# The gate's second product moved from VectorE to GpSimd, with a ScalarE copy out of PSUM, in a fused attention and feed-forward layer

### Which function is being tuned?

```python
def attention(x):                                   # x: 8 x 512 x 256
    q, k, v = rope(x @ Wq.T), rope(x @ Wk.T), x @ Wv.T    # 2*16 maps, width 8; 16 heads, width 16
    o1, o2 = softmax(q1 @ k1.T * scale) @ v, softmax(q2 @ k2.T * scale) @ v
    attn = o1 - lam * o2
    return (attn * rsqrt(mean(attn ** 2) + eps) * gamma * (1 - LAMBDA_INIT)) @ Wo.T

def feed_forward(x):                                # hidden width 682
    h1, h3 = x @ ternary(w1).T, x @ ternary(w3).T
    return (silu(h1) * h3) @ ternary(w2).T

x = x + attention(layernorm(x))
x = x + feed_forward(layernorm(x))
```

### What does the change do?

The product with B moves from VectorE to GpSimd. ScalarE first copies B out of PSUM into a buffer `linear`, scaled by 0.125; that copy releases B's bank (semaphore `b_used`). GpSimd multiplies `gate` and `linear` in SBUF into `g` (`gated`). `gate` and `linear` have two buffers each. The cast to the high half comes two slots later than before, and so does GpSimd's subtraction. The table of jobs puts the last blocks earlier: A of blocks 4 and 5 at slots 51 and 55 (before 53 and 59), B of blocks 3, 4 and 5 at 49, 53 and 57 (before 51, 55 and 61). In each slot TensorE's pair of row scores still comes first. The counts of `post_ready` (jobs made) and `post_used` (jobs read) are now apart, since B counts in the first alone.

```diff
-A_AT = (35, 39, 43, 47, 53, 59)
-B_AT = (37, 41, 45, 51, 55, 61)
+A_AT = (35, 39, 43, 47, 51, 55)
+B_AT = (37, 41, 45, 49, 53, 57)
...
-        gate = sb("gate", [HB, T], F32)
+        gate = sb("gate", [HB, 2, T], F32)
+        linear = sb("linear", [HB, 2, T], F32)
...
+            if name == "B":
+                return b_used, NB * b + n + 1
...
+            def copy_linear(b, m):
+                act.wait_ge(post_ready, NREADY * b + POST_READY["B", m] + 1)
+                wait(act, gated, NB * b + m - 1)
+                act.activation(linear[:, m % 2, :], job_bank("B", m, b)[0:HB, :], ACT.Copy, scale=0.125).then_inc(b_used, 1)
+
             def g_high(b, m):
-                act.wait_ge(post_used, NPOST * b + POST_USED["B", m] + 1)
+                act.wait_ge(gated, NB * b + m + 1)
                 act.copy(gT[:, 0, m, :], g[:, m % 2, :]).then_inc(ghi_done, 1)
...
+                        elif name == "B":
+                            copy_linear(i - 1, n)
...
-                    for cat, name, n in jobs_at(t - 1, i):
+                    for cat, name, n in jobs_at(t - 3, i):
                         if name == "B" and post:
                             g_high(i - 1, n)
...
             def gate_a(b, m):
-                dve.wait_ge(post_used, NPOST * b + POST_USED["A", m])
                 dve.wait_ge(tanh_done, NB * b + m + 1)
-                dve.scalar_tensor_tensor(out=gate[:, :], in0=th[:, m % 2, :], scalar=1.0,
+                wait(dve, gated, NB * b + m - 1)
+                dve.scalar_tensor_tensor(out=gate[:, m % 2, :], in0=th[:, m % 2, :], scalar=1.0,
                                          in1=job_bank("A", m, b)[0:HB, :], op0=ALU.add,
                                          op1=ALU.mult).then_inc(post_used, 1)
-
-            def gate_b(b, m):
-                dve.wait_ge(post_used, NPOST * b + POST_USED["A", m] + 1)
-                dve.wait_ge(post_ready, NPOST * b + POST_USED["B", m] + 1)
-                wait(dve, glo_done, NB * b + max(m - 1, 0))
-                dve.scalar_tensor_tensor(out=g[:, m % 2, :], in0=gate[:, :], scalar=0.125,
-                                         in1=job_bank("B", m, b)[0:HB, :], op0=ALU.mult,
-                                         op1=ALU.mult).then_inc(post_used, 1)
...
-                        for cat, name, n in jobs_at(t - 1, i):
-                            if name == "B":
-                                gate_b(i - 1, n)
...
+            def gate_linear(b, m):
+                pool.wait_ge(post_used, NPOST * b + POST_USED["A", m] + 1)
+                pool.wait_ge(b_used, NB * b + m + 1)
+                if m == 0:
+                    pool.wait_ge(pre_ready, NPRE * min(b + 2, B - 1) + 2)
+                wait(pool, ghi_done, NB * b + m - 1)
+                wait(pool, glo_done, NB * b + m - 1)
+                pool.tensor_tensor(g[:, m % 2, :], gate[:, m % 2, :], linear[:, m % 2, :], ALU.mult).then_inc(gated, 1)
...
                     for cat, name, n in jobs_at(t - 2, i):
+                        if name == "B" and post:
+                            gate_linear(i - 1, n)
+                    for cat, name, n in jobs_at(t - 4, i):
                         if name == "B" and post:
                             g_low(i - 1, n)
```

More of the change, by code:

```diff
@@ L125 @@
 POST_USED = ({("AT", n): n for n in range(2)} | {("OP", n): 2 + n for n in range(2)} | {("X2T", n): 4 + n for n in range(2)}
-             | {("A", m): 6 + 2 * m for m in range(NB)} | {("B", m): 7 + 2 * m for m in range(NB)})
-NPRE, NPOST = len(PRE_USED), len(POST_USED)
+             | {("A", m): 6 + m for m in range(NB)})
+POST_READY = POST_USED | {("A", m): 6 + 2 * m for m in range(NB)} | {("B", m): 7 + 2 * m for m in range(NB)}
+NPRE, NPOST, NREADY = len(PRE_USED), len(POST_USED), len(POST_READY)
 def job_batch(cat, name, k, i):
@@ L286, in build @@
         tanh_done = sem("tanh_done")
+        b_used = sem("b_used")
+        gated = sem("gated")
         ghi_done = sem("ghi_done")
@@ L475, in take_bank @@
                     if job >= 5:
-                        pe.wait_ge(post_used, NPOST * b + POST_USED["AB"[(job - 5) % 2], (job - 5) // 2] + 1)
+                        pe.wait_ge(*job_used("AB"[(job - 5) % 2], (job - 5) // 2, b))
                     return job_bank(name, n, b)
@@ L693, in copy_attnT @@
             def copy_attnT(b, c):
-                act.wait_ge(post_ready, NPOST * b + POST_USED["AT", c] + 1)
+                act.wait_ge(post_ready, NREADY * b + POST_READY["AT", c] + 1)
                 act.copy(attn_parts[:, 0, c, :], d_bank[BANK["AT", c]][:, :]).then_inc(attn_high, 1)
             def x2_high(b, c):
-                act.wait_ge(post_ready, NPOST * b + POST_USED["X2T", c] + 1)
+                act.wait_ge(post_ready, NREADY * b + POST_READY["X2T", c] + 1)
                 act.copy(x2T[:, 0, c, :], job_bank("X2T", c, b)[:, :]).then_inc(x2h_done, 1)
             def tanh(b, m):
-                act.wait_ge(post_ready, NPOST * b + POST_USED["A", m] + 1)
+                act.wait_ge(post_ready, NREADY * b + POST_READY["A", m] + 1)
                 if m >= 2:
@@ L828, in residual @@
             def residual(b, h):
-                dve.wait_ge(post_ready, NPOST * b + POST_USED["OP", h] + 1)
+                dve.wait_ge(post_ready, NREADY * b + POST_READY["OP", h] + 1)
                 if h == 0:
@@ L1129, in out_normalise @@
                 if q == 0:
-                    wait(pool, post_ready, NPOST * (b - 1) + POST_USED["AT", 1] + 1)
+                    wait(pool, post_ready, NREADY * (b - 1) + POST_READY["AT", 1] + 1)
                 pool.wait_ge(o_rms_done, 8 * b + q + 1)
```

### What did one profiled run look like?

One profiled execution on the slowest core, in us unless ns is written; L12 is line 12 of the kernel. 1 busy time (PEld: TensorE's weight loads), 2 busy tenths in 40 slices (PEclk: granted clock), 3 DMA queues, 4 the chain that ended last, 5 costly groups with the idle time before them and its releaser, 6 DMA issues. The chain is left out here.

```text
span 1038.9 us, 18247 instructions
## 1 busy us (share of the span) xinstructions
PE 907.7 (87%) x6150; PEld 334.3 (32%) x6150; DVE 874.6 (84%) x1658; ACT 729.9 (70%) x1379; POOL 605.2 (58%) x1110
## 2 busy tenths in 40 slices
PE   4289988889998899989998899989999899989957
PEld 2112222233342333433342333433343333333334
DVE  4997788889988899889988999889987999899224
ACT  2116787778877788678877788678867888778703
POOL 1103854587556855586657854686657855355642
PEclk9656799999999999999999999999999999999978
DMA  5310121102020112002020112002020111000000
GB/s 185 119 44 2 40 75 42 32 32 73 22 62 23 62 52 73 21 32 72 22 83 22 43 52 73 22 32 73 22 82 32 37 48 52 22 3 2 21 21 21
DMA packets 41918, 47.93 MB, mean 46 GB/s; under 512 B 3894, under 2 KB 34402, under 8 KB 41826
## 3 DMA queue, kind: packets, MB, share of 16 engines
q1 hardware_dynamic: 41826, 46.76, 14.1%
HBM read 29.45 MB, written 17.30 MB: 45 GB/s over the span
## 5 line engine op out<-in xcount | busy, mean ns | idle before, releaser
L777 DVE TENSOR_REDUCE row_max<-s 128x1 f32<-128x512 f32 x1024 | 649.4, 682 | 59.3 <-PE s L507 56.2
L647 ACT ACTIVATE probs<-st 128x512 f32<-128x512 f32 x1024 | 556.3, 598 | 150.0 <-PE st L495 143.0
L507 PE MATMUL s<-k_stack,q_stack 32*128 32x512 f16 x1024 | 263.1, 400 | 46.0 <-DVE row_max L777 44.4
L495 PE MATMUL st<-q_stack,k_stack 32*128 32x512 f16 x1024 | 274.2, 394 | 6.7 <-ACT probs L647 0.4
L518 PE MATMUL o_bank<-probs,v_sb 128*17 128x512 f32 x2048 | 277.9, 616 | 0.7 <-ACT o_sb L670 0.7
L507 PEld LDWEIGHTS s<-k_stack,q_stack 32*128 32x128 f16 x1024 | 62.4, 91 | 321.3 <-DVE row_max L777 240.6
L1124 POOL TENSOR_TENSOR o_rms<-o_ms,minus_half 128x8 f32<-128x8 f32 x64 | 106.5, 1663 | 5.0
L1139 POOL TENSOR_TENSOR gT<-x1n,gT 114x512 f16<-114x512 f32 x48 | 55.6, 1158 | 74.4 <-ACT gT L710 74.4
L1105 POOL TENSOR_SCALAR o_mul<-o_scaled,neg_lam 128x128 f32<-128x128 f32 x64 | 39.1, 611 | 99.9 <-DVE o_scaled L803 99.8
L576 PE MATMUL d<-x2T,t 128*114 128x512 f16 x336 | 89.5, 389 | 6.3 <-DVE x2T L840 6.3
L495 PEld LDWEIGHTS st<-q_stack,k_stack 32*128 32x128 f16 x1024 | 70.4, 91 | 69.9 <-ACT probs L647 61.2
(11 more groups left out here) (133 smaller groups left out, 1037.6 us busy)
## 6 DMA issues: line engine op xcount, KB each, us to landing
q_stack<-stack_q SPq DMA_DIRECT2D x64, 128.0 KB, 2.2
k_stack<-stack_k SPq DMA_DIRECT2D x64, 128.0 KB, 2.3
x_pre<-in_x SPq DMA_DIRECT2D x8, 512.0 KB, 4.0
stack_q<-parts SPq DMA_DIRECT2D x8, 512.0 KB, 2.7
stack_k<-parts SPq DMA_DIRECT2D x8, 512.0 KB, 3.2
q_stack<-max_rows SPq DMA_DIRECT2D x256, 2.0 KB
x_res<-in_x SPq DMA_DIRECT2D x8, 512.0 KB, 3.9
out<-x SPq DMA_DIRECT2D x8, 512.0 KB, 2.9
```

Of the source, the lines that this page charges most:

```text
L495: pe.matmul(st_bank[j][:, :], k_stack[rows, q, chunk * P:chunk * P + P], q_stack[rows, q, :], start=True, stop=True).then_inc(st_ready, 1)
L507: pe.matmul(s_bank[S_BANKS[n]][:, :], q_stack[rows, q, tile * P:tile * P + P], k_stack[rows, q, :], start=True, stop=True).then_inc(s_read ...
L647: act.activation(probs[:, q % 2, chunk, 2 * pair + j, :], st_bank[j][:, :], ACT.Exp, scale=exp_unit).then_inc(exp_done, 1)
L777: dve.tensor_reduce(row_max[:, q % 2, m // 2, max_slot(m, j):max_slot(m, j) + 1], s_bank[S_BANKS[16 * q + 2 * m + j]][:, :], AX.X, ALU.max ...
```

### What were the times without the change?

| | before |
|---|---|
| median of 3 runs | 1040.19 us (1038.65 to 1042.39) |
| the profiled execution | 1040.77 us, span 1038.9 us |
| PE (TensorE) busy | 907.7 us, 87% |
| DVE (VectorE) busy | 874.6 us, 84% |
| ACT (ScalarE) busy | 729.9 us, 70% |
| POOL (GpSimd) busy | 605.2 us, 58% |

### What did the forecast say?

VectorE was taken to set the pace in slots 35 to 63, the limit passing to ScalarE after the change. 1040 - 9.5 + 5 = 1035.5 us; predicted 1035 us, between 1023 and 1047.

### Faster or slower?

The kernel needs nearly the same time, 0.48% more.

The changed kernel takes 1046.0 us (median of 20 runs, 1040.15 to 1052.91) against 1040.2 us (20 runs, 1036.56 to 1043.33): ratio 1.0048, interval 1.0033 to 1.0063. It is about 5 us slower; the forecast was 5 us faster.

A forecast was written before the change was run, and what follows sets the result against it.

The forecast's parts named there:

- 9.5 us won in seven batches: Slots 35 to 63: 0.45 us kept per eight-slot stretch, times 21 (three stretches a batch, seven batches), about 9.5 us.
- 5 us lost behind them: After the seven batches: end of the last batch about 4 us later, extra copies in the batch before about 1 us.
- the mechanism of the end: Last batch: six blocks need about 2.4 us each on GpSimd, 1.73 us before; last subtraction ends about 4 us later.
- VectorE sets the pace: Slots 35 to 63: VectorE's 14.0 us of work fills eight slots of 13.61 us; TensorE's next row scores wait for it.
- ScalarE becomes the limit: Eight slots: two more copies bring ScalarE to about 13.3 us, so only 0.3 to 0.7 of 1.36 us is kept.
- one stretch was taken three times: Slots 35 to 63: 0.45 us from the one eight-slot stretch read, applied to three such stretches in each batch.
- its 0.3 to 0.7 us: Eight slots, 482.35 to 495.96 us: the part kept of the 1.36 us taken off VectorE.
- GpSimd's product costs little while attention runs beside it: Eight slots of 13 us: GpSimd's product of about 1.27 us fits beside the 1.15 us subtraction, off the path.
- the batch before the last, priced at 1 us: Batch before the last: no row maxima run for long, so the extra ScalarE copies cost about 1 us.
- The prediction's other side: ScalarE's copies hold exponentials; stretches gain nothing or lose 0.2 us each; with the longer end, 1048 us; slower had 0.25.

### Why was the prediction wrong?

**The main cause of the slower time is the end.** The last batch's feed-forward part runs alone, and there GpSimd must do both the product (1.27 us) and the subtraction (1.16 us) of each block in a row: a block each 2.55 us where it was 1.73 us. With the last batch alone put back as it was, its product on VectorE, the kernel took 1037.5 us, ratio 0.9967 to the kernel before instead of 1.0048: 8.4 us, more than the whole loss. The forecast was a sum, 9.5 us won in seven batches less 5 us lost behind them; measured are 3.4 us won and 8.4 us lost.

The prediction had the mechanism of the end and put it at 4 us, and in the profile the last subtraction does come 4.0 us later (19.8 against 15.8 us after the low half of x2T, the feed-forward part's input). Between the two profiled executions (1043.94 us, and 1039.72 us with the last batch put back) the end differs by 4.65 us. The remaining 3 to 4 us appear only in the medians: the first of these profiles lies 2.1 us below its kernel's median, the second 2.2 us above. The changed kernel's time goes with the granted clock: its eight runs with a mean clock of 0.933 or less have a median of 1048.4 us, the six with 0.941 or more 1042.0 us. The clock averaged 0.937 over its 20 runs and 0.943 over those with the last batch put back; no run isolates what the clock costs.

**The step that failed: "VectorE sets the pace", because its work adds up to the length of the slots.** The prediction summed VectorE's work in eight slots to 14.0 us against 13.6 us measured and took that for the limit. The sum is too high, since the times of instructions that queue overlap (a gate product of 0.68 us starts at 482.67 us and the next instruction at 483.26 us): VectorE was busy 13.49 of these 13.61 us, and 12.46 of 12.98 us after the change. And being busy did not make it the limit. With VectorE's product cut to 8 of 512 columns and nothing added anywhere, 22 us less work on it, the kernel won 4.5 us: slots 35 to 55 kept their length (34.23 against 34.30 us, means over five batches of a profile), and nearly all that was won lies in slots 56 to 58, where a row score had waited for VectorE (4.73 against 5.79 us). An engine that is nearly always busy can still have work queued that nobody waits for yet: its share says how much it does, not what ends a slot.

**The next step failed too: that ScalarE becomes the limit and its copies take the rest.** The prediction gave ScalarE 13.3 us of work in the eight slots with the change; it was busy 12.15 of 12.98 us. With the copies cut from 0.597 to 0.178 us in six batches, 15 us of work, the kernel won 1.4 us at the most likely, within the uncertainty.

**And one stretch was taken three times.** The eight slots that the prediction read won 0.63 us, inside its 0.3 to 0.7 us; but the three stretches of eight from slot 35 on won 0.72, lost 0.28 and won 0.34 us, and slots 0 to 34 lost 0.27 us.

**What set the length of several slots was order, and the prediction did not price it.** (A slot is one of the 64 steps of a batch in the pipeline; the gate's jobs stand in slots 35 to 63.) It counted neither the new places of the jobs nor the cast that comes two slots later. The table of jobs alone, with the product still on VectorE, made the kernel 1.05% slower, about 10.9 us: each cast of the gate's output to its high half then stood on ScalarE right before a copy of o_sb (the attention's output) or of the row maxima, and such a slot takes 1.96 us instead of about 1.5. In slots 35 to 63 that cost 0.77 us a batch, 5.4 us in seven. The rest of the 10.9 us lies elsewhere: the profile with the new table alone is longer by 2.7 us before the second batch's attention (which starts at 180.8 to 185.8 us in the eight profiles), by 0.53 us a batch in slots 0 to 34, and in the last iteration with attention, at a granted clock of 0.97 instead of 1.00, by 2.2 us; why was not settled. The late cast took the 10.9 us back (ratio 1.0000 with table and late cast). The move of the product to GpSimd won about 0.33% beyond that, with intervals that just overlap (slots 35 to 63 took 48.36 us without the move and 47.90 with it), since in two slots of a batch VectorE's late row maximum had held up a row score and the transposed scores behind it. In all, by the run with the last batch put back, the seven batches won 3.4 us where 9.5 us were forecast.

**What was right:** GpSimd's product costs little while attention runs beside it: with the last batch put back, ScalarE's cast waited for it 1.6 us in all over the seven batches. For the batch before the last, priced at 1 us, the profiles show between nothing and 1.1 us (slots 31 to 62 took 51.04 us before, 51.09 in the changed kernel, and 52.15 in a profile of the same program at a lower clock). The prediction's other side, 1048 us, lies near the measured 1046.0 us by luck: it had ScalarE's copies holding up the exponentials until the seven batches gain nothing or lose, and they won 3.4 us.

**What stays open:** what the slots' length comes down to in the end. With VectorE relieved, with ScalarE relieved, and with the late cast alone, slots 35 to 63 took 47.55, 47.49 and 47.55 us. With VectorE relieved and with the late cast alone TensorE was busy 29.70 and 29.69 of 30 us in these slots (28.97 in the changed kernel), which points to its own stream; but with ScalarE relieved it was busy 29.23 us in the same window, and no run shortened that stream, so it is not shown. Nor is it shown why slots 0 to 34 grew in each of these (67.53, 67.33 and 68.15 us, before 67.23) and gave a part of the gain back.

### What carries over to other kernels?

Work moved off an engine in a pipeline is worth what the last wait of each slot gives back, so read which instruction stands between two steps of the pacing chain, slot by slot, before adding up busy time. Where a change brings a new order along with the move, price the order by itself: here each of its two parts, the new table and the late cast, was worth about three times the move, in opposite directions. Multiply no gain of one stretch by the number of stretches without looking at the others. Look at the end of the program separately: an engine with slack in the steady state becomes the only path where nothing else runs, and a move can be left out for that last piece.

### What did the runs show of the hardware?

GpSimd needs 1.29 us for the product of two float32 tiles of 114 by 512, where VectorE's with one of them in PSUM took 0.68 us, a ratio of 1.9. The Trainium skill, GPSIMD Engine Reference, section 3.1, gives a ratio of 1.96 for the addition of two float32 tiles with 2048 columns. The trace has nearly the same ratio, for another operation at 512 columns.

ScalarE's copy with a constant scale took 0.597 us and the tanh of the same shape, whose scale is a column in SBUF, 0.688 us. The Trainium skill, ScalarE: Activation LUTs, section "What ACT_TABLE_LOAD costs", says that each operand of one value per partition adds about 93 ns. The trace agrees with 91 ns, so the tanh's time is 0.09 us too much for the copy.

The same 38 matmuls of the last down product took 4.32 us in the profile of the kernel before, at a granted clock of 1.00 (2.4 GHz). They took 5.99 us with the last batch's product put back on VectorE and 6.04 us in the changed kernel, at a mean of 0.74 and 0.73, that is partly at 1.2 GHz. In the stretch ahead of them TensorE was busy 4.22 of 5.50 us (clock 1.00) in the first, 4.10 of 6.00 us (1.00) in the second, and 4.21 of 10.20 us (0.84) in the third. The first two stretches are alike and the clock behind them is not, so a difference of 1.7 us at the end of a single profile is not to be put down to a change without a second run.
